# QKV, attention and projection of a transformer layer merged into one pipeline over token slices

**Trace summary.** One profiled execution on the slowest core, in us unless ns is written; L12 is line 12 of the kernel. 1 busy time (PEld: TensorE's weight loads), 2 busy tenths in 40 slices (PEclk: granted clock), 3 DMA queues, 4 the chain that ended last, 5 costly groups with the idle time before them and its releaser, 6 DMA issues.

```text
span 1656.5 us, 22357 instructions; the slowest of 8 cores (1612.4 to 1656.5 us)
## 1 busy us (share of the span) xinstructions
PE 1229.2 (74%) x6890; PEld 676.7 (41%) x6890; DVE 668.9 (40%) x1465; ACT 713.3 (43%) x1101; POOL 421.4 (25%) x448
## 2 busy tenths in 40 slices
PE   7999756776776776356655739888887887887875
PEld 2444322222222222113323427565655655655653
DVE  4111461332133031143455464454645455454635
ACT  2222256666575666311211105454543554454533
POOL 1000011212112111122112002535353533444422
PEclk9999878888798798767767659998999999999987
DMA  9310011011011010493222242105147326526162
GB/s 227 55 32 7 2 36 28 15 36 35 10 33 36 10 33 13 120 309 83 83 90 69 83 153 64 28 27 182 60 165 308 98 78 239 202 89 226 29 208 81
DMA packets 60361, 152.63 MB, mean 92 GB/s; under 512 B 27227, under 2 KB 36812, under 8 KB 55512
## 3 DMA queue, kind: packets, MB, share of 16 engines
q0 software_dynamic: 40800, 104.34, 20.3%
q1 hardware_dynamic: 18438, 34.29, 7.2%
q10 hardware_dynamic: 1010, 12.59, 2.2%
HBM read 213.89 MB, written 65.09 MB: 168 GB/s over the span
## 4 chain that ended last, share of the span: by engine, by line
PE 42%; DVE 17%; ACT 13%; issue 12%; DMA 7%; POOL 4%; another core or an unknown queue 3%; DVEq 1%; ACTq 0%; SPq 0%; POOLq 0%
ACT attAB L683 10%; PE pp L637 8%; PE pp L426 7%; PE pp L480 7%; PE pp L655 5%; DMA xg<-xb_d,ixX 4%; PE pp L518 3%; PE pp L439 3%; POOL attAB L1179 3%; PE pp L461 3%; PE pp L463 3%; DVE yb L1107 2%; DMA ytsl<-ys_d 2%; DVE gub L1134 2%
## 5 line engine op out<-in xcount | busy, mean ns | idle before, releaser
L683 ACT ACTIVATE attAB<-pp,consts_s 128x1024 bf16<-128x1024 f32 (+1 forms) x320 | 303.6, 984 | 199.6 <-PE pp L463 197.6
L637 PE MATMUL pp<-xT,wgu_s 128*128 128x256 bf16 x2944 | 347.9, 278 | 16.1 <-issue 9.5
L637 PEld LDWEIGHTS pp<-xT,wgu_s 128*128 128x128 bf16 x2944 | 290.0, 100 | 65.3 <-issue 23.1
L480 PE MATMUL pp<-attAB,vaug 128*65 128x512 bf16 (+3 forms) x640 | 197.6, 395 | 147.9 <-POOL attAB L1179 86.1
L655 PE MATMUL pp<-wd_s,aT 128*128 128x512 bf16 x736 | 194.6, 413 | 56.7 <-DVE aT L1138 45.7
L790 ACT ACTIVATE sgb<-pp,gsb 128x256 bf16<-128x256 f32 x184 | 88.3, 480 | 310.0 <-PE pp L637 215.4
L1179 POOL TENSOR_TENSOR attAB<-attAB,cmask_s 128x256 bf16<-128x256 bf16 x128 | 92.8, 733 | 479.6 <-ACT attAB L683 477.2
L480 PEld LDWEIGHTS pp<-attAB,vaug 128*65 128x65 bf16 x640 | 54.5, 121 | 278.8 <-issue 277.5
L903 DVE CAST ytst<-pp 65x1024 bf16<-65x1024 f32 x32 | 38.9, 1218 | 311.0 <-PE pp L480 310.5
L1134 DVE TENSOR_SCALAR gub<-gub 128x512 bf16<-128x512 bf16 x184 | 56.8, 309 | 240.5 <-ACT gub L794 222.8
L655 PEld LDWEIGHTS pp<-wd_s,aT 128*128 128x128 bf16 x736 | 70.8, 102 | 171.8 <-issue 115.8
(11 more groups left out here) (169 smaller groups left out, 1352.4 us busy)
## 6 DMA issues: line engine op xcount, KB each, us to landing
xr<-x_n POOLq DMA_DIRECT2D x16, 512.0 KB, 4.6
wgu_s<-wgu ACTq DMA_DIRECT2D x4, 2048.0 KB, 20.0
r_d<-x1f SPq DMA_DIRECT2D x16, 512.0 KB, 3.2
qswp<-qkraw SPq DMA_DIRECT2D x56, 128.0 KB, 2.4
ys_d<-ytst SPq DMA_DIRECT2D x64, 65.0 KB
xsl<-x_t POOLq DMA_DIRECT2D x4, 1024.0 KB, 13.3
wqk<-wqk SPq DMA_DIRECT2D x4, 1024.0 KB, 18.3
ytsl<-ys_d SPq DMA_DIRECT2D x8, 512.0 KB
```

Source lines behind the costliest of these rows:

```text
L480: i = pe.matmul(psy[0:65, h * 512 + o:h * 512 + 512], vaug[:, j * 1056 + (2 * c + h) * 66:j * 1056 + (2 * c + h) * 66 + 65], at[:, h * 512 ...
L637: k = pe.matmul(bank(n % 3)[:, gu * 256:(gu + 1) * 256], w[:, at:at + 128], x[:, c * 256:(c + 1) * 256], start=(c == 0), stop=(c == NCH - 1))
L683: act.activation(attAB[n % 3][:].rearrange("p (b t) -> p b t", t=512)[:, :, 0:w], P[n % 2][:].rearrange("p (b t) -> p b t", t=512)[:, :, 0:w],
```

**Starting point.**

- time, median of 3 runs: 1662.35 us
- the profiled execution's own time: 1658.2 us
- span of its slowest core (core 1): 1656.5 us
- spans of all cores: 1612.4 to 1656.5 us
- busy, share of the span: PE / DVE / ACT / POOL: 74% / 40% / 43% / 25%
- chain that ended last, by engine: PE 42%, DVE 17%, ACT 13%, issue 12%, DMA 7%

**Reference program.**

```python
qkv = x @ W_attn + b_attn                       # 1024 -> 3 x 1024
q, k, v = split(qkv); q, k = rope(q), rope(k)
att = softmax(causal(q @ k.T / 8))
x1 = layernorm(x + (att @ v) @ W_proj + b_proj)
scores = x1 @ router_w.T + router_b             # top 2 of 8, softmax of the two
for e in range(8):
    g = x1 @ gate_up_w[e].T + gate_up_b[e]      # 1024 -> 2048
    a = clip(gate) * sigmoid(1.702 * gate) * (clip(up) + 1)
    out += (a @ down_w[e].T + down_b[e]) * cw[:, e]
y = layernorm(x1 + out)
```

**Modification.** One list of steps replaces the three first stages. The order is slice by slice (Q), in it pair of heads by pair (c), in it key tile by key tile. Slice 0's QKV stands ahead. Then every step holds one attention tile and, between its scores and the value matmuls of the tile three steps back, units: groups of up to 8 matmuls for the next slice (qk, v) or the last one (bc, pj, xt, ro, cw, bi: broadcast of the reciprocal sums, projection, transposes, router, share transposes, expert bias). The last slice's back part stands behind the last tile. Units alternate between two PSUM banks; the values of a pair have two banks, one per head, used by each pair in turn. W_attn is no longer kept: 256 KB of it are loaded per qk unit, 1 MB per half of v and slice. Values go from SBUF to SBUF, no longer through DRAM. q is kept for one slice, zero-padded in place of k. Exponentials have four buffers in place of three. The first expert's weights are loaded during the attention of slice 3, the second's behind it. The routing table and the experts' loop stay as they were.

```diff
+    def front_of(Q, c, at):
+        n = len(at)
+        k, v, q = (3, 1, 2) if n == 4 else (3, n // 2 + 1, n - 2)
+        units[at[k]].append(("qk", Q + 1, 8 + c))
+        units[at[v]].append(("v", Q + 1, c % 4, c // 4))
+        units[at[q]].append(("qk", Q + 1, c))
...
+    for Q in range(4):
+        for c in range(8):
+            at = [step((Q, c, j)) for j in range(4 * Q + 4)]
+            rotations(Q, c, at)
+            if Q < 3:
+                front_of(Q, c, at)
+            if Q > 0:
+                back_of(Q - 1, c, at)
...
+    def unit_bank(u):
+        return bank(6 + unit_no[u] % 2)
...
+        def values(t):
...
+            for h in range(2):
+                if j == 0 and pair > 0:
+                    pe.wait_ge(S["y_ev"], 2 * pair - 1 + h)
+                i = pe.matmul(bank(4 + h)[0:65, o:512],
...
+        def unit(u):
+            b = unit_bank(u)
+            if unit_no[u] >= 2:
+                v = all_units[unit_no[u] - 2]
+                pe.wait_ge(S[READ[v[0]]], kind_no[v])
+            if u[0] == "qk":
+                _, Q, m = u
+                n = kind_no[u] - 1
+                pe.wait_ge(S[f"d_x{Q % 2}"], 16 * (Q // 2 + 1))
+                pe.wait_ge(S[f"d_wq{n % 4}"], 16 * (n // 4 + 1))
+                for c in range(NCH):
+                    i = pe.matmul(b, wq[n % 4][:, c * 128:(c + 1) * 128],
+                                  xsl[Q % 2][:, c * 512:(c + 1) * 512],
+                                  start=(c == 0), stop=(c == NCH - 1))
...
+        for s in range(len(tile)):
+            if tile[s]:
+                scores(tile[s])
+            for u in units[s]:
+                unit(u)
+            for t in av_at.get(s, ()):
+                values(t)
...
+        for s in range(len(tile)):
+            if tile[s]:
+                exponentials(tile[s])
+            for u in units[s]:
+                evict(u)
...
+        def rotate(Q, m):
+            k, n, c = m // 8, rope_no[(Q, m)], m % 8
+            x, y, done = raw[k][n % 2], swp[k][n % 2], "roped_k" if k else "roped_q"
+            dve.wait_ge(S[f"d_cs{Q % 2}"], 32 * (Q // 2 + 1))
+            dve.wait_ge(S[f"d_s{'qk'[k]}{n % 2}"], 64 * (n // 2 + 1))
+            own.put(dve.tensor_tensor(x[:], x[:], cc[Q % 2][:], ALU.mult))
+            own.put(dve.tensor_tensor(y[:], y[:], ss[Q % 2][:], ALU.mult))
...
+        def load_wq(n):
+            m = qk_order[n][2]
+            if n >= 4:
+                sp.wait_ge(S["qk_mm"], n - 3)
+            sp.dma_start(out=wq[n % 4][:], in_=wqk_i[:, m * NCH * 128:(m + 1) * NCH * 128]
+                         ).then_inc(S[f"d_wq{n % 4}"], 16)
```

More of the change, by code:

```diff
@@ L21 @@
 NBLK = 23
-NX1 = 10
+LAG = 3
+NATT = LAG + 1
+NYT = 12
 XROW = 514
@@ L159, in sync, with _front_plan, step, rotations @@
             self.eng.wait_ge(self.sem, self.n)
+def _front_plan():
+    tile, units, notes = [], [], []
+    def step(t=None):
+        tile.append(t)
+        units.append([])
+        notes.append([])
+        return len(tile) - 1
+    def front_of(Q, c, at):
[4 more added lines that the diff above has]
+        units[at[q]].append(("qk", Q + 1, c))
+        if c == 1 and Q < 2:
+            notes[at[3]].append(("x", Q + 2))
+    def rotations(Q, c, at):
+        if c > 0 and Q < 3:
+            q, p = Q + 1, c - 1
+        elif c == 0 and Q > 0:
+            q, p = Q, 7
+        else:
+            return
+        notes[at[1]].append(("rope", q, 8 + p))
+        notes[at[3]].append(("rope", q, p))
+    def back_of(t, c, at):
+        n = len(at)
+        m = n // 2
+        if c == 0:
+            notes[at[0]] += [("xr", t), ("prep", t, 0)]
+            notes[at[2]].append(("prep", t, 1))
+            notes[at[6]].append(("rows", t))
+            notes[at[7]].append(("spread", t))
+        elif c == 1:
+            notes[at[0]].append(("prep", t, 2))
+            notes[at[2]].append(("prep", t, 3))
+            for b in range(8):
+                units[at[2 + b // 2]].append(("bc", t, b))
+        elif c in (2, 3):
+            b = 2 * (c - 2)
+            units[at[1]].append(("pj", t, b, 0))
+            units[at[2]].append(("pj", t, b, 1))
+            units[at[m]].append(("pj", t, b + 1, 0))
+            units[at[m + 2]].append(("pj", t, b + 1, 1))
+            notes[at[n - 1]].append(("norm", t, b))
+        elif c in (4, 5, 6):
+            b = c - 4
+            units[at[1]].append(("xt", t, b, 0))
+            units[at[2]].append(("xt", t, b, 1))
+            units[at[m]].append(("ro", t, b))
+            if c == 6:
+                units[at[m]].append(("xt", t, 3, 0))
+                units[at[m + 1]].append(("xt", t, 3, 1))
+                units[at[n - 1]].append(("ro", t, 3))
+        else:
+            notes[at[0]].append(("pick", t))
+            notes[at[3]].append(("odds", t))
+            notes[at[4]].append(("share", t))
+            units[at[n - 3]].append(("cw", t))
+            for b in range(4):
+                for h in range(2):
+                    units[at[n - 2 + b // 2]].append(("bi", t, b, h))
+        if c in (3, 4):
+            notes[at[0]].append(("cast", t, 2 * (c - 3)))
+            notes[at[1]].append(("cast", t, 2 * (c - 3) + 1))
+    last = None
+    for c in range(8):
+        a, b, v = step(), step(), step()
+        units[a].append(("qk", 0, 8 + c))
+        units[b].append(("qk", 0, c))
+        units[v].append(("v", 0, c % 4, c // 4))
+        if last is not None:
+            notes[b].append(("rope", 0, 8 + last))
+            notes[v].append(("rope", 0, last))
+        last = c
+        if c == 3:
+            notes[v].append(("x", 1))
+    notes[step()] += [("rope", 0, 15), ("rope", 0, 7)]
+    for Q in range(4):
+        for c in range(8):
+            at = [step((Q, c, j)) for j in range(4 * Q + 4)]
[4 more added lines that the diff above has]
+                back_of(Q - 1, c, at)
+            if Q == 3 and c == 2:
+                notes[at[0]].append(("weights", 0))
+    last_tile = len(tile) - 1
+    for i in range(LAG):
+        a = step()
+        if i == 0:
+            notes[a] += [("xr", 3)] + [("prep", 3, b) for b in range(4)]
+    notes[a].append(("weights", 1))
+    notes[a].append(("rows", 3))
+    notes[step()].append(("spread", 3))
+    for c in range(8):
+        units[step()].append(("bc", 3, c))
+    for b in range(4):
+        for h in range(2):
+            a = step()
+            units[a].append(("pj", 3, b, h))
+        if b % 2 == 1:
+            notes[a].append(("norm", 3, b - 1))
+    for b in range(4):
+        a = step()
+        notes[a].append(("cast", 3, b))
+        units[a].append(("xt", 3, b, 0))
+        units[a].append(("xt", 3, b, 1))
+        if b:
+            units[step()].append(("ro", 3, b - 1))
+    a = step()
+    units[a].append(("ro", 3, 3))
+    notes[a] += [("pick", 3), ("odds", 3), ("share", 3)]
+    return tile, units, notes, last_tile
@@ L229, in build_nc @@
     bvrep = M.at("bvrep_s", [128, D], BF16)
-    qkraw = M.at("qkraw", [128, 16 * T], BF16)
-    vaug = M.at("vaug", [128, 16 * 1056], BF16)
[L232 to L238, removed]
+    wq = [M.at(f"wq{i}", [128, NCH * 128], BF16) for i in range(4)]
+    wv = M.at("wv_s", [128, NCH * 512], BF16)
@@ L239, in build_nc @@
+    qz = [M.at(f"qz{h}", [128, 8 * 512], BF16) for h in range(2)]
+    attAB = [M.at(f"attAB{i}", [128, 1024], BF16) for i in range(NATT)]
+    ytst = [M.at(f"ytst{i}", [65, 1024], BF16) for i in range(2)]
+    att_end = M.off
+    x1_at = M.off
     bv_s = M.at("bv_row", [1, D], F32)
     bp_s = M.at("bp_row", [1, D], F32)
[L241 to L244, removed]
@@ L269, in build_nc @@
[L269 to L273, removed]
+    M.off = x1_at
+    x1f = [M.at(f"x1f{i}", [128, D], F32) for i in range(4)]
+    ytsl = M.at("ytsl", [128, NYT * 512], BF16)
+    sel16 = M.at("sel16", [16, NCH * 128], BF16)
+    srow16 = M.at("srow16", [16, 512], BF16)
+    wproj16 = M.at("wproj16", [128, NCH * D], BF16)
@@ L297, in build_nc @@
     ixO = M.at("ixO", [128, 2 * NBLK], U32)
-    top = M.off
-    M.off = over
+    assert M.off <= 229368, M.off
+    M.off = low
+    wgu, wds = [], []
+    for s in range(2):
+        wgu.append([M.at(f"wgu{s}{h}_s", [128, GUROW], BF16) for h in range(2)])
+        wds.append(M.at(f"wd{s}_s", [128, NCH * D], BF16))
+    over = M.off
+    ctab = M.at("ctab_s", [128, CT_N], F32)
     ohl = M.at("ohl", [128, 32 * 128], BF16)
@@ L369, in jslice, with tok, hcols, y_at @@
         return tqs, Q * 512 + 512 - tqs
[L372 to L396, removed]
-    order = [q // 2 if q % 2 == 0 else NBLK - 1 - q // 2 for q in range(NBLK)]
+    def tok(b):
+        return slice(b * 128, (b + 1) * 128)
+    def hcols(h):
+        return slice(h * 512, (h + 1) * 512)
+    order = [q // 2 if q % 2 == 0 else NBLK - 1 - q // 2 for q in range(NBLK)]
+    def y_at(t, c):
+        return (8 * t + c) % NYT * 512
+    def x1T_of(t, b):
+        return x1T[b % 2 if t == 3 else 0]
+    starts = [s for s, t in enumerate(tile) if t]
+    av_at = {}
```

(205 more changed lines are left out.)

753 lines of the change are left out of this document (290 added, 463 removed).

**Estimate beforehand.** PE was taken to bound the merged stages: 545 us of work stretched to 655, with 20 of loading and 100 exposed making 775 to 785 us in place of 985. With the experts' 670 us unchanged, it predicted 1455 us, between 1380 and 1540.

**Effect.** Change in run time: -9.9%.

The kernel after takes 1499.56 us (median; before 1662.82 us in the same comparison). The ratio is 0.9012, with a 95% interval of 0.8989 to 0.9035: 163 us faster.

The account below looks back on a forecast made before the run.

Parts of the forecast that it names:

- three of its four terms: Whole kernel: 20 us start, 655 us pipeline, 100 us exposed projection and routing table, 670 us experts.
- The claim that the gain comes from QKV and projection moving into attention's gaps: First three stages: QKV of slices 1 to 3 and back part of 0 to 2 fill attention's gaps; about 205 us less.
- the wait for the mask goes: Attention: value matmuls no longer wait for masks, as values stand three tiles back; no size given.
- The sum's mis-sized term: Merged QKV, attention and projection: 545 us of PE work, stretched to 655 us.
- stretched by a fifth: Pipeline: evictions in two banks, value banks used by each pair in turn, and weight loads lengthen 545 us to 655.
- 135 us for the projection: Projection stage: PE work scaled to the full clock, 250 x 0.69 x 0.78 = 135 us.
- ACT's work fit beneath: Pipeline: ACT's 320 us in attention, about 400 with QKV's evictions and casts, fits beneath PE's work.
- Evictions of units: Pipeline: evictions in two banks named first among causes of the stretch by a fifth, 545 to 655 us.
- the start (19 us for 20): Start of the kernel: 20 us of loading stay exposed.
- the tail (103 for 100): Behind the pipeline: last slice's projection and routing table stay exposed, some 60 and 40 us.
- the experts (672 for 670): Experts' loop after the first gather: its 670 us stay.
- The strongest way to a slower kernel: Front: in-order stops, clock about 0.75, 244 units each waiting 1.24 us; front about 1220, time some 1900 us; slower 0.06.

**Why the prediction was right in its sign and range, and wrong about the source.**

The prediction was 1455 us, between 1380 and 1540, and faster; measured were 1499.56 us, for 1662.82 before. Direction, range and three of its four terms held. Below, the front is all that runs up to the first gather of the experts: it ended at 988.5 us before and at 820.7 after (medians of the eight cores).

- **Main cause.** Attention starved for want of scores issued ahead. Before, a value matmul waited for its tile's exponential and mask while scores of later tiles stood behind it on PE, and at the end of each pair of heads PE issued none until the last value matmul was out; ACT then had nothing to do. PE waited 138 us for exponentials and masks, ACT 198 us for scores, ACT was busy 304 of 486 us, and PE's mean granted clock was 0.84. With only attention's order changed in the old kernel (values three tiles behind their scores, no stop between pairs of heads, and a fourth exponential buffer for it), attention fell from 486 to 339 us, the clock there rose to 0.97, the front ended at 839.6 us, and the kernel took 1512.89 us. That is 149 of the 168 us, without any merging. How much of it each of the three brings was not measured. The Trainium skill says the same of the order, in "PSUM — Partial Sum Buffer", section "Engine vs sequencer instructions": a weight load may overlap matmuls in flight, but matmuls start and complete in program order. This case agrees: scores stood behind value matmuls that waited 138 us in all.
- **The claim that the gain comes from QKV and projection moving into attention's gaps** is the step that did not hold as it was put. The deeper queue of tiles, which the prediction named in half a sentence (the wait for the mask goes) and gave no price, brings 149 us by itself, the lost stop between pairs included; with it in place the merging takes the front only from 839.6 to 820.7 us. The merging is worth much only where the depth is missing: with the values put back right behind the next tile's scores, the merged kernel ended its front at 864.5 us, 124 earlier than the kernel before, and these 124 too include the lost stop. It did not do so by removing the waits, of which 99 of the 138 us stood again, but by running QKV and projection beside them.
- **Why the two do not add.** Both take their gain from the same two things. From 19 us to the first gather PE was busy 668 and idle 297 us before, 616 and 203 with the depth alone, 613 and 234 with the merging alone, 611 and 197 with both. The same matmuls take 52 to 57 us less once the mean clock is 0.86 and not 0.81, and that can be won only once; most of the idle time too goes with either part.
- **Why so little is left for merging.** In the old kernel with the depth alone, QKV and attention take 515 us with PE busy 453, so only 62 us are free. In the merged kernel the stretch from the first QKV matmul to about the last value matmul takes 705 us, with PE busy 561, and the part behind it falls from 304 to 103 us. So 201 us were moved out of the tail; 108 us of that came back as PE work, which has to be done anyway, and 82 us as more idle PE time (144 for 62). The rest is 11 us, on these two cores.
- **The merged parts are dearer by themselves.** With the changed kernel's slices, loads and depth, but QKV and projection as blocks between the attention slices, the front ended at a median of 940.5 us, 101 us behind the old stages with the same depth. Interleaving first has to earn that. About half of it is the same matmuls at a lower mean clock (PE busy 666 us for 616), the rest idle time; which waits make that up stays open.
- **The sum's mis-sized term** was the pipeline: 655 us from the start of QKV, and 705 were measured. The prediction scaled PE's work to the full clock (busy time times clock) and had 545 us of it, to be stretched by a fifth. Scaled alike, the measured 53 us at 0.80 and 509 at 0.91 are some 505 us, so the work was put 40 us too high, partly because the rates of single windows were taken for whole stages (135 us for the projection, where 163 busy at 0.67 make 110). The stretch was two fifths. Of the 200 us that it added, 56 are the clock and 144 idle time: 45 us of scores that waited for exponentials, where the sum had let ACT's work fit beneath at no cost, 32 us for the two value banks, 36 us in the QKV of the first 512 tokens, the rest small. Evictions of units, which the prediction blamed first, are among the 18 us of all other waits in the pipeline. That the total came within the range is in part luck: the two errors offset each other in part.
- **The QKV of the first 512 tokens** takes 89 us with PE busy 53. DVE stood in a fill of 14.1 us when the first value group had to be evicted; in the old kernel the same fill ended at 36 us, ahead of the first value group's eviction at 53. With the fill cut to the elements that are needed, PE's wait fell from 15.7 to 1.3 us, the front ended at 806 us, 15 earlier, and the kernel took 1478.16 us. That the issuing of swap transfers by SP sets this stretch was not borne out: with half of them issued by ACT, the first value matmul still came at 115 us (113 in the changed kernel), though the fill was then still in place and ACT's evictions stood behind its issuing.
- **Right:** the start (19 us for 20), the tail (103 for 100), the experts (672 for 670). The strongest way to a slower kernel, in-order engines standing behind each other until the clock falls to 0.75 and every unit waits for its eviction, did not come: the pipeline ran at clock 0.91.

**What to carry to other kernels.**

When two engines in a pipeline wait for each other and neither is full, first look at what the in-order engine issues ahead of its blocked instruction, also where one loop ends and the next begins: values three tiles behind their scores in place of one, across pairs, and one more buffer brought 149 us in a few lines, where the restructured kernel brought 168. Two remedies that fill the same engine's idle time need not add, so price each alone, by the idle time and the clock that the other leaves. And work that is split finer in order to be hidden should be priced unhidden as well; here that was 101 us. A fill that was harmless becomes a wait when the order of work around it changes.

**What was not expected of the hardware.**

PE's busy time for the same work differed between kernels. In attention the mean granted clock was 0.84 with PE busy 336 of 486 us, and 0.97 with 284 of 339: the same matmuls (1279 and 1278 records) became 52 us shorter in sum, and that is a third of the depth's gain.

The fill on DVE took 14138 ns for 16896 bf16 elements per partition, and a fill of 512 took 485 ns: 0.83 ns per element between the two. The Trainium skill states in "VectorE: DVE Perf Modes", section "Zero memsets can be issued as uint32 (trn2)", that a fill takes one cycle per element whatever the type; with the 0.96 GHz that its page "Trainium Kernel Development and Optimization", section "NeuronCore Architecture", gives for VectorE, that would be an estimate of 17.6 us. The trace does not agree with that figure, and the measured 14.1 us decides.
